# A new order of all stages in the five instruction streams of an attention and feed-forward layer

**Trace summary.** One profiled execution on the slowest core, in us unless ns is written; L12 is line 12 of the kernel. 1 busy time (PEld: TensorE's weight loads), 2 busy tenths in 40 slices (PEclk: granted clock), 3 DMA queues, 4 the chain that ended last, 5 costly groups with the idle time before them and its releaser, 6 DMA issues.

```text
span 247.0 us, 3781 instructions; the slowest of 8 cores (243.5 to 247.0 us)
## 1 busy us (share of the span) xinstructions
PE 176.5 (71%) x1108; PEld 82.6 (33%) x1122; DVE 190.1 (77%) x467; ACT 196.3 (79%) x225; POOL 147.5 (60%) x125
## 2 busy tenths in 40 slices
PE   0453824768689877778687788798639778985892
PEld 0323603224333422223233224232205222742591
DVE  3278999898989587997999899888867865349715
ACT  2486857697599897999999999999946999982632
POOL 8675080898658969795042559870890879682001
PEclk9995895556999999999999956999988999999578
DMA  3820144304104300000000000000000000000101
GB/s 81 238 8 7 53 134 128 102 3 172 52 2 112 82 0 0 3 0 0 5 0 0 5 0 1 0 3 0 0 3 3 0 0 3 0 4 0 42 0 44
DMA packets 6085, 7.97 MB, mean 32 GB/s; under 512 B 810, under 2 KB 5106, under 8 KB 5778
## 3 DMA queue, kind: packets, MB, share of 16 engines
q1 hardware_dynamic: 6066, 7.73, 11.0%
HBM read 5.56 MB, written 2.10 MB: 31 GB/s over the span
## 4 chain that ended last, share of the span: by engine, by line
DVE 40%; PE 37%; ACT 10%; issue 8%; DMA 3%; POOL 1%; SPq 1%; DVEq 0%; ACTq 0%; another core or an unknown queue 0%
DVE mx L1229 12%; PE psO L734 12%; PE psM L783 6%; PE psS L721 5%; ACT Pt L895 4%; DVE Rt L1114 4%; PE psM L703 3%; DVE Ut L1107 3%; PE psM L840 3%; DMA kc<-consts 3%; DVE early L1107 2%; PE psS L762 2%; PE psM L752 2%; DVE xn L1089 2%; DVE msp L1278 1%
## 5 line engine op out<-in xcount | busy, mean ns | idle before, releaser
L1229 DVE TENSOR_REDUCE mx<-psM 128x1 f32<-128x512 f32 (+4 forms) x96 | 59.3, 653 | 7.6 <-PE psM L787 3.9
L895 ACT ACTIVATE Pt<-psS 128x1024 f32<-128x1024 f32 (+2 forms) x60 | 53.6, 938 | 11.0 <-PE psS L724 8.0
L783 PE MATMUL psM<-KA,QA 128*128 128x512 bf16 (+3 forms) x114 | 35.6, 358 | 19.1 <-DVE mx L1229 11.6
L494 POOL TENSOR_TENSOR Rt<-Rt,Ut 128x2048 f32<-128x2048 f32 (+1 forms) x6 | 22.9, 3809 | 30.0 <-ACT Rt L907 30.0
L721 PE MATMUL psS<-QA,KA 128*128 128x512 bf16 (+3 forms) x139 | 35.4, 341 | 3.7 <-ACT Pt L895 2.9
L538 POOL TENSOR_TENSOR Rt<-Rt,mB 128x2048 f32<-128x2048 f32 (+3 forms) x10 | 33.5, 3348 | 5.2 <-DVE mB L1269 2.7
L734 PE MATMUL psO<-Pt,V 128*32 128x512 f32 (+3 forms) x288 | 28.9, 498 | 1.1 <-issue 0.5
L783 PEld LDWEIGHTS psM<-KA,QA 128*128 128x128 bf16 x120 | 10.8, 102 | 47.6 <-DVE mx L1229 31.2
L531 POOL TENSOR_SCALAR Rt<-Rt,rcv 128x512 f32<-128x512 f32 (+3 forms) x36 | 22.4, 622 | 4.8 <-ACT Rt L911 2.0
L494 POOL TENSOR_TENSOR Rt<-Rt,early 128x1536 f32<-128x1536 f32 (+2 forms) x6 | 18.5, 3088 | 9.2 <-ACT Rt L907 9.2
L721 PEld LDWEIGHTS psS<-QA,KA 128*128 128x128 bf16 x144 | 13.0, 100 | 22.8 <-ACT Pt L895 8.8
(11 more groups left out here) (165 smaller groups left out, 368.7 us busy)
## 6 DMA issues: line engine op xcount, KB each, us to landing
QA<-q_parts SPq DMA_DIRECT2D x6, 192.0 KB
KA<-k_parts SPq DMA_DIRECT2D x6, 192.0 KB
q_parts<-sp SPq DMA_DIRECT2D x2, 384.0 KB, 2.6
k_parts<-sp SPq DMA_DIRECT2D x2, 384.0 KB, 2.9
QA<-q_parts SPq DMA_DIRECT2D x6, 96.0 KB
KA<-k_parts SPq DMA_DIRECT2D x6, 96.0 KB
x<-x SPq DMA_DIRECT2D x2, 256.0 KB, 4.9
w_sb<-w SPq DMA_DIRECT2D x2, 256.0 KB, 7.3
```

Source lines behind the costliest of these rows:

```text
L494: engine.tensor_tensor(tile(k), tile(k), Ut[k % 2][:, :, 0:span(k)[1]], ALU.add).then_inc(pass_done_by, 1)
L783: last = nc.tensor.matmul(o[:, s - s0, :], queries(s, P * tb, P), KA[:, kh, s, 0:kn], start=s == s0, stop=not diag, skip_group_check=True)
L895: nc.scalar.activation(Pt[:, n % PR, hr[0]:hr[1], 0:w], scores_of(i, hr[1] - hr[0], w), ACT.Exp).then_inc(s_free[i % 2], 1)
L1229: nc.vector.tensor_reduce(mx[:, kh, i0:i0 + ns, tb], misc(u)[:, 0:ns * kn].rearrange("p (s k) -> p s k", s=ns), AX.X, ALU.max if s0 < N_ST ...
```

**Old kernel.**

| | us |
|---|---|
| median of 3 runs | 248.26 (246.96 to 255.49) |
| span of the profiled execution, slowest core | 247.0 |
| spans of the 8 cores | 243.5 to 247.0 |
| TensorE busy | 176.5 (71%) |
| VectorE busy | 190.1 (77%) |
| ScalarE busy | 196.3 (79%) |
| GpSimd busy | 147.5 (60%) |

**Computes.**

```python
qkv = layernorm(x) @ qkv_w.T              # 16 heads of 8, rotary on q and k
# heads 0-5: softmax(q k^T / sqrt(8)) v
# heads 6-9, hyperbolic:
tq = sqrt(1/curv + sum(q*q)); tk = sqrt(1/curv + sum(k*k))
arg = maximum(-curv * (q k^T - tq tk^T), 1 + 1e-7)
scores = 1 / (eps + sqrt(1/curv) * arccosh(arg)) + causal_bias
# then softmax(scores) v
# heads 10-15: q and k normalised to length 1, softmax(sqrt(8) q k^T) v
x = x + layernorm(concat(heads) @ proj_w.T + proj_b)
h = relu(layernorm(x) @ ternary(W1) + b1)
x = x + layernorm(h @ ternary(W2) + b2)
```

**Patch.**

`ORDER` is written anew as a whole, with the same stages. The entries of `CHOICE` that differ put these passes elsewhere: the deviation of the second half's first layer norm from GpSimd to ScalarE, and that of the projection of the last piece from ScalarE to GpSimd; the square of step 3 from GpSimd to ScalarE; the root's addition of step 11 from GpSimd to VectorE; the distance of step 5 from ScalarE to GpSimd, those of steps 10 and 11 from GpSimd to VectorE; the shift of step 9 from VectorE to GpSimd and that of step 11 from GpSimd to VectorE. Where the order changes, the banks of PSUM are dealt in the new order too, since a unit's bank is its index modulo two.

```diff
--- before.py
+++ after.py
@@ -174,23 +174,26 @@
 
 
 ORDER = """
-hv qpad*2 a_stats a_norm fills xT kpad qpad*2 curv kpad qpad kpad qpad*3 qkv*4 hp a_stats square kpad n_power n_scale
-n_heads a_norm n_term n_root hx split*2 xT ht w_abs part*2 ht*2 qkv*2 ht hv qkv*2 load*2 square n_root hs*3 n_power hs
-w_tot hp n_scale hx h_ln h_root w_tern n_heads n_term max_h split*2 max_h*5 hs*4 part*2 h_cosh h_lnd fill*2 hv max1
-hs*2 h_ln max_h h_root max_h ht*2 max1 load max1 fill h_ln max1 max_h*3 ht*2 hm_u hs hm_root hm_dist fill h_ln max0
-max1 hv max1 hm_split h_root*2 fill h_cosh m_split1 pv*2 fill mth mts1 max0*2 max_h mb max_h h_cosh pv*2 mb*2 h_inv
-h_cosh fill oev mb fill max_h fill h_lnd max_h*2 pv max_h fill*2 h_lnd max_h max0 max_h*2 pv max0 h_inv pv fill h_exp
-ot hv h_inv max1 max_h fill*2 pv h_pv oev h_exp h_lnd hs*4 fill*2 h_inv max_h*3 h_pv hs pv fill ot fill hs*3 h_ln pv
-load pv h_root h_ln fill h_root max_h*2 fill h_exp max0 max1 max0*3 max1 max0 h_exp max0 max_h*2 max0 fill*2 h_cosh*2
-m_split0 hv pv*2 max_h h_pv max_h h_pv hs fill hs mts0 fill h_lnd hv*2 hs*3 fill max_h*5 h_ln fill hs max_h h_root
-pv*2 hs pv max0 fill*2 hs max_h oev fill max1 max_h h_lnd max1 hm_root pv hm_u max1*3 h_ln fill hm_dist max1*2 fill
-max1 hm_split h_root h_inv h_cosh max1*2 pv*2 fill mth max0*2 oev_h max0 max1 mb*2 m_split1 h_lnd mb pv mb max0*3
-h_cosh mts1 max0 ot h_inv*2 ot_h max0 h_exp*2 fill*2 max0*4 h_pv h_lnd hs h_pv hs fill*2 oev max0 h_inv hs pv*2 fill
-hs*2 fill*2 hs fill h_ln h_exp ot fill hs*2 h_root pv max0*2 fill max0*3 pv max0*4 h_ln hv h_exp pv h_root max0 yT
-max0 fill max0 m_split0 fill h_cosh mts0 h_pv hs*2 fill*2 pv proj pv*2 h_pv h_cosh h_ln fill*4 oev c_mid h_lnd fill hs
-pv h_ln c_norm h_root*2 h_inv pv h_lnd fill*2 cT f1*4 fill h_inv pv fill*2 h_cosh*2 hv pv fill*2 h_exp ot h_lnd h_exp
-f2 pv*2 h_inv h_pv*2 oev h_lnd oev_h fill*2 h_inv ot_h ot pv*2 oev yT hv proj h_pv oev_h h_exp ot h_exp ot_h oev h_pv
-hv oev_h yT c_mid ot_h ot yT c_norm cT c_out proj*2 f1 c_mid*2 f1 cT*2 f1 c_norm*2 f2 f1 f2 c_out f2 c_out*2
+hv qpad hv kpad qpad kpad qpad a_stats fills a_norm xT curv a_stats kpad qpad*3 qkv*4 hp square kpad n_power n_scale
+qpad n_heads n_root a_norm n_term hx w_abs split*2 ht xT part*2 ht qpad ht qkv*2 ht qkv*2 hs square hs n_power hp
+n_root w_tot hs hx h_ln max_h h_root load hs load n_scale max_h n_heads n_term max_h*2 split hs*2 split max_h hs
+part*2 w_tern fill*2 h_cosh h_lnd max1 max_h hs max1 hv h_ln hs max_h*2 h_root hs max1 h_ln load fill max1 ht load
+fill max_h ht max1 max_h*2 ht*2 hm_u hs hm_root hv hm_dist max0 h_ln max1 hm_split h_root fill pv fill pv m_split1
+h_root mth h_cosh mts1 max0*2 pv mb*2 max_h mb pv max_h oev h_cosh h_inv h_cosh fill max_h mb fill max_h*3 h_lnd*2
+fill*2 max_h max0 pv max_h fill pv ot h_inv fill max_h*2 pv h_inv h_exp fill max_h fill max0 max1 hv pv h_exp hs
+h_pv hs*2 fill oev hs*2 h_lnd fill h_pv pv fill max_h h_inv hs fill hs pv h_ln max0 fill hs h_root ot h_ln h_root
+max1 max_h fill pv max0 max1 max0 h_exp max_h*2 max0 fill max_h max0 fill h_exp max0 h_cosh max_h hs*2 hv max_h pv
+m_split0 h_pv*2 h_cosh max_h mts0 hs fill hs fill max0 pv max_h hv max_h h_lnd fill max_h pv h_ln max_h hs fill
+max_h hs h_root max_h hs pv max_h pv fill hs fill max_h oev max0 fill max1*2 hm_u h_lnd hm_root max1 hv h_ln hm_dist
+pv max1 fill max1 fill max1 hm_split max1*2 h_root max1*2 h_inv h_cosh mth max1 fill max0*2 mb h_lnd pv mb*2
+m_split1 max0 mb max0 ot h_cosh max0*2 mts1 pv oev_h max0*3 h_inv ot_h h_inv max0 h_exp fill*2 pv h_pv oev h_exp
+max0 pv max0 h_lnd hs fill max0 fill hs fill hs fill pv fill hs fill h_ln max0 pv h_inv h_pv hs*2 fill h_root ot
+h_exp max0 hs fill max0*2 hs fill yT h_ln pv max0*4 h_exp h_root max0*4 fill m_split0 pv mts0 h_pv h_cosh hs fill*2
+hs pv proj pv h_ln h_cosh fill h_pv pv fill*2 oev fill pv c_mid h_lnd hs c_norm fill pv fill h_root h_inv cT f1*2
+h_ln h_lnd h_root h_cosh h_inv fill f1 pv fill h_cosh f1 fill*2 pv fill h_exp h_lnd fill h_exp f2 h_pv pv ot h_inv
+hv pv h_lnd fill h_pv hv oev fill oev_h hv ot ot_h pv oev h_inv yT ot h_exp proj h_pv h_exp pv oev_h oev ot_h h_pv
+yT oev_h c_mid ot_h ot c_norm hv proj cT c_out yT proj f1 c_mid f1 c_mid cT*2 c_norm f1 c_norm f2 f1 f2 c_out f2
+c_out*2
 """
 
 
@@ -208,11 +211,11 @@
 
 
 CHOICE = {
-    "rstd": [1, 0, 0, 0, 0, 0, 1, 0, 1, 1, 1, 1, 1, 1],
-    "square": [1, 1, 2, 0, 0, 1, 2, 1, 1, 1, 1, 1],
-    "add_root": [0, 0, 0, 0, 0, 0, 0, 0, 0, 0, 0, 0],
-    "distance": [2, 0, 0, 0, 0, 2, 2, 0, 0, 0, 0, 0],
-    "shift": [0, 0, 0, 0, 0, 1, 0, 0, 0, 1, 0, 0],
+    "rstd": [1, 1, 0, 0, 0, 0, 1, 0, 1, 1, 1, 0, 1, 1],
+    "square": [1, 1, 2, 2, 0, 1, 2, 1, 1, 1, 1, 1],
+    "add_root": [0, 0, 0, 0, 0, 0, 0, 0, 0, 0, 0, 1],
+    "distance": [2, 0, 0, 0, 0, 0, 2, 0, 0, 0, 1, 1],
+    "shift": [0, 0, 0, 0, 0, 1, 0, 0, 0, 0, 0, 1],
     "ht": [0, 0, 0, 0, 1, 1, 1, 0],
 }
 HT = [u for u in STAGES if u[0] == "ht"]
```

**Estimate beforehand.** Idle time, not work, was to decide, with ScalarE setting the pace from 160 to 180 us. From 248.26 us, minus 1.5 (hole), minus 1 (start), plus 1 (new waits), it forecast 246.8 us, range 242.0 to 251.5.

**Outcome.** New time over old: 1.0091, so slower.

| | before | new order |
|---|---|---|
| median of 6 runs, us | 251.88 (246.96 to 256.41) | 250.14 (249.74 to 251.82) |
| ratio to before, 95% interval | | 1.0091 (1.0047 to 1.0136) |
| span of the profiled execution, slowest core | 247.0 | 248.0 |
| spans of the 8 cores | 243.5 to 247.0 | 240.9 to 248.0 |
| mean of the 8 spans | 245.2 | 245.2 |

What follows compares the result with a forecast made beforehand.

Steps and rivals of the forecast that it cites:

- the hole: ScalarE's 5.70 us wait before the exponential at 187.22 us, during the split of maxima; the new order doesn't clearly close it.
- the start: Statistics of the second half move into VectorE's 4.4 us wait for the projections: about 1 us saved.
- new waits: Charge of 1 us for waits elsewhere, since other stages are rearranged as thoroughly.
- The size of the hole: An estimated 1.5 us saved there, since one group of products for the hyperbolic scores now follows the score fills.
- closing the hole: Case in which ScalarE's wait before the exponential at 187.22 us closes wholly: 242 us.
- The other side: Late VectorE or GpSimd: wait grows by a 3.44 us addition, another of about 3 us opens; 254 us; slower chance 0.15.

**Why the prediction was wrong.**

The forecast was 246.8 us, 0.6% less than before; measured were 250.14 us and 0.9% more (1.0047 to 1.0136). Its sum was: 1.5 us saved at the hole near 180 us, where ScalarE waits while the maxima of heads 0 to 3 are split; 1 us saved at the start; 1 us lost to new waits. At the hole the new order saved more than that. What failed are the other two terms, which together were put at nothing and cost 4 to 5 us.

**The main cause.** Outside the hole the new order is slower by 1.9%. This shows when both orders are freed of the collision in the hole by the same added wait (GpSimd's addition starts only behind the split): the old order then took 244.01 us (0.977 of the kernel before) and the new one 247.84 (0.996), and the mean of the cores 240.2 and 243.8 us. The largest piece of it that was found is at the start. The new order puts two zeroings of the query tile QA on GpSimd late, into the moment when VectorE computes the norms for the query and key heads. Two instructions of VectorE on 24 and 32 columns then take 2.24 and 1.86 us, on all eight cores; in the order before they take 0.47 and 0.18. With these zeroings put back ahead of the projections, and the added wait kept, the mean of the cores fell by 1.8 of the 3.6 us, and the slowest core by 1.0. With the zeroings put back and nothing else, the new order took 249.64 us beside 250.19 of the kernel before (means of all runs 249.02 and 250.18, 0.995), and its slowest core ended 1.3 us sooner.

**The start: the term had the wrong sign.** The prediction had the statistics move into VectorE's wait for the projections, for 1 us. That wait did shrink, from 4.4 to 2.3 us. But the prediction had looked only at what moved on VectorE. What moved on GpSimd in the same lines of the list, the zeroing, took the gain back: ScalarE took up the norms at 20.8 us instead of 19.3, and the first root of the hyperbolic maxima came at 66.3 us, mean of the cores, against 64.0 before. One score fill more is done by then, so not all of the 2.3 us is loss; with the zeroing early and nothing else changed it came at 65.2.

**The hole: it stays, as forecast, but it is a race.** The prediction named the split of the maxima beside GpSimd's addition as the cause and said that the new order would not clearly part them. In the profiled execution ScalarE's wait was 4.6 to 4.9 us on three cores, where before it was 5.5 to 6.2 us on all eight. On the other five it was some 0.1 us: there the last instruction of the split began 0.07 to 0.09 us before the addition, on the three it came 0.18 to 0.19 us behind it. The prediction saw one hole of one size; it is a race of two engines with a margin of 0.1 to 0.2 us. The metric is the slowest of eight cores, so five winners bring it little. The mean of the eight spans was 245.2 us in either kernel, the slowest 247.0 and 248.0, and the spans spread over 7.1 us instead of 3.5.

**The size of the hole: mis-sized, to the other side.** Saved there were to be 1.5 us, since one group of products now follows the score fills behind the split. With one wait added in the kernel before, so that GpSimd's addition starts behind the split, the kernel took 244.01 us, ratio 0.977 (0.965 to 0.989): 5.7 us, more than the stuck instruction (3.14 us) and nearly the whole wait. The wait at that place fell to 0.77 us. While VectorE stands, TensorE is busy 0.89 of 4 us, and the clock granted for the next 4 us is 0.68 of full speed; with the wait it is 1.00. The same wait in the new order gave 247.84 us, 0.996 (0.992 to 0.9998), a gain of about 3 us. So at the hole the new order had saved some 2.4 us by the ratios, or 3.4 by the mean times, and not 1.5. That closing the hole would bring the new order to 242 us, as the prediction had it, did not come out: it still took 247.84.

**New waits, 1 us: mis-sized.** Freed of the late collision the new order is 1.9% slower than the old one, 4 to 5 us, where this term and the start together were to cost nothing. (The old order's ratio has a wide interval, 0.965 to 0.989; the difference of 3.6 us in the mean of the cores is the steadier figure.) About half is the zeroing, by the mean of the cores; the ratios would give it more (0.996 to 0.984), but they stand on different runs of the kernel before. The rest has no cause shown. The trace puts it between 120 and 160 us, where ScalarE did 35.28 us of work on the slowest core against 39.46 before, after having been ahead (busy up to 120 us, mean of the cores: 96.5 against 94.2 us), and where the granted clock was 0.82 and 0.76 instead of 1.00 and 0.74. That the lower clock is the reason was not shown: leaving out 14 of the 32 products of weights and values of one round left the fall of the clock where it was on six of eight cores (on the other two it came between 100 and 104 us instead) and changed the time of neither order. With the old list up to the second hyperbolic maxima and the new one behind, the cores without a collision ended 1 to 1.5 us later than with the old list throughout, in one execution of each.

**The other side.** The prediction's way to a slower kernel, GpSimd's addition in the hole grown and a second wait in the saturated stretch, with 254 us, did not come. The second collision was at the start and with a zeroing.

Left open: the sign of the true gap. The 0.9% rests on three of the six first runs of the kernel before (247.8 us on average). In 56 later runs that kernel had medians of 249.2 to 251.1 us, and against those the new order's 250.14 lies between 0.4% above and 0.4% below. The forecast gain came out against none of them. And what the rest of the new order's second half costs was seen only by single executions.

**What to carry to other kernels.**

Where small instructions of VectorE feed a chain and GpSimd runs long ones beside them, read the start times of both on every core, not the mean duration: a margin of a few tenths of a microsecond is a race, and of eight cores some lose it (three in the profiled execution of the new order). One wait that puts GpSimd behind the small chain brought 2.3% in the old order, where rearranging the whole list brought nothing that could be measured. And judge such a change by the spans of all cores: with the zeroing put back the mean of the cores fell by 2.7 us and the slowest, which is the metric, by 1.3. When a list of stages is rewritten, follow what moved on the engine that is not the bottleneck too, zeroings included.

**What the runs showed of the hardware that was not expected.**

- A MEMSET of GpSimd holds up VectorE as an addition does: TENSOR_SCALAR on 128x24 took 2.24 us beside 1.83 us of zeroing, 0.47 without. Both end at about 20.6 us, though VectorE's record begins 0.37 us before that of the zeroing: in the records a small lead was no protection here. Of the instruction behind it, on two inputs, 1.86 against 0.18 us, the records don't tell whether it was held up itself or stood behind the first. The Trainium skill, "SBUF — State Buffer", section "Who interferes with whom", says that an instruction of VectorE with two inputs in SBUF contends with a GpSimd instruction that reads SBUF, and not with one that only writes it; by that rule it stood behind the first, and no run here parts the two.
- A cast of 128x16 took 4.41 us beside a GpSimd addition of 4.56 us, 0.20 us otherwise. A reduction of VectorE was not held up: that of the maxima took 0.19 us at 178.53 us of the kernel before, inside GpSimd's addition (178.40 to 181.84).
- A stuck instruction of 3.1 us cost 5.7 us (with the added wait, 0.977 of the time); TensorE's granted clock was 0.68 in the 4 us behind it and 1.00 without it. No run parts the clock's share from that of the wait.
- One more fall of the granted clock, to 0.64 and 0.63 over 4 us (100 to 104), went with 2.5 us more on the two cores that had it, in a stretch of 65 us.
